# Third to fourth layer of a four-layer cross-attention kernel: the joined weight turns at the head of each drained pair, the next token load ahead of the last store, the output-weight split ahead of a norm

## The edit

There are three parts. In body 8 of L2, the joined slot of a pair is done before the pair's own work, on TensorE, ScalarE and VectorE, and no longer behind it. The load of L3's batch 1 (tokens and context) is issued between the two stack steps at the head of L2's body 9, and no longer after L2's last store. In body 0 of L3, the statistics of the norm of batch 1 stand in step 2, and no longer in step 1 ahead of the split of wo.

```diff
--- before.py
+++ after.py
@@ -375,6 +375,18 @@
             for g in range(2):
                 stack_step(sp, 0, 0, None, False, g)
 
+    def load_next(sp, v, vf, u):
+
+        since(sp, "pe_T", ahead(v, u))
+        if has_ln:
+
+            since(sp, "dve_xn", vf * TT + TT)
+        if EARLY and v < 2:
+            sp.wait_ge(prev.sem["out_st"], 32 if v == 0 else 16 * NB)
+        sp.dma_start(xin[:], rows_of(x_in, vf + 1)).then_inc(sem["x_in"], 16)
+        if not SPLIT:
+            sp.dma_start(cin[:], rows_of(ctx_in, vf + 1)).then_inc(sem["c_in"], 16)
+
     def sync_join(sp, part):
 
         if part == 0:
@@ -393,8 +405,9 @@
             since(sp, "w_lo", 2 * KC)
             load_weight(sp, 3)
         else:
-            for g in range(2):
-                stack_step(sp, 0, 0, None, False, g)
+            stack_step(sp, 0, 0, None, False, 0)
+            load_next(sp, 0, 0, 0)
+            stack_step(sp, 0, 0, None, False, 1)
 
     def stack_step(sp, v, vf, vb, B, g):
 
@@ -473,16 +486,8 @@
             if ph.joined and v == NB + 1:
                 ph.joined.sync_join(sp, 2)
 
-            if N:
-                since(sp, "pe_T", ahead(v, u))
-                if has_ln:
-
-                    since(sp, "dve_xn", vf * TT + TT)
-                if EARLY and v < 2:
-                    sp.wait_ge(prev.sem["out_st"], 32 if v == 0 else 16 * NB)
-                sp.dma_start(xin[:], rows_of(x_in, vf + 1)).then_inc(sem["x_in"], 16)
-                if not SPLIT:
-                    sp.dma_start(cin[:], rows_of(ctx_in, vf + 1)).then_inc(sem["c_in"], 16)
+            if N and not (EARLY and not SPLIT and v == 0):
+                load_next(sp, v, vf, u)
             if SPLIT and F:
                 if v == 0:
                     sp.wait_ge(prev.sem["pe_O"], NB * TT)
@@ -694,6 +699,8 @@
                 sa = back_step(vf, vb, g, 2)
                 sp_ = back_step(vf, vb, g, 3)
                 for p in range(NPAIR):
+                    if ph.joined and v == NB:
+                        ph.joined.scalar_join(act, g, p)
                     if F and p == NPAIR - 1 and not (EARLY and v == 0 and g < 2):
                         high_qk(act, vf, g)
                     if B and p == NPAIR - 1:
@@ -725,8 +732,6 @@
                                         Pb[:, t, h], ps[:, B_A + t, (h % 2) * S:(h % 2 + 1) * S], ACT.Exp,
                                         bias=negmax[:, t, h:h + 1], accum_out=sums[:, sa[1], t, h:h + 1])
                             last.then_inc(sem["act_exp"], 1)
-                    if ph.joined and v == NB:
-                        ph.joined.scalar_join(act, g, p)
                 if ph.joined and v == NB + 1 and g < 2:
                     ph.joined.scalar_join(act, g)
                 for j in late_weights(v, g):
@@ -848,7 +853,7 @@
         def body(v, vf, vb, vo, u):
             F, B, O, N = front(v), back(v), outp(v), nxt(v)
             for g in range(STEPS):
-                if has_ln and N and g == 1:
+                if has_ln and N and g == (2 if EARLY and v == 0 else 1):
                     norm_stats(dve, vf + 1)
                 if has_ln and N and g == 2:
 
@@ -863,6 +868,8 @@
                 sa = back_step(vf, vb, g, 2)
                 sp_ = back_step(vf, vb, g, 3)
                 for p in range(NPAIR):
+                    if ph.joined and v == NB:
+                        ph.joined.vector_join(dve, g, p)
                     if sp_ is not None:
 
                         n = unit(sp_[0], sp_[1], 2 * p + 1)
@@ -895,8 +902,6 @@
                                 nc.vector.tensor_reduce(negmax[:, t, 2 * p:2 * p + 2],
                                                         ps[:, B_A + t, :].rearrange("p (h s) -> p h s", h=2),
                                                         AX_X, ALU.max, negate=True).then_inc(sem["dve_max"], 1)
-                    if ph.joined and v == NB:
-                        ph.joined.vector_join(dve, g, p)
                 if O and g in (1, 2):
                     add_output(v, u, vo, g - 1)
                 if F and g == 3:
@@ -1130,6 +1135,8 @@
                 sa = back_step(vf, vb, g, 2)
                 sp_ = back_step(vf, vb, g, 3)
                 for p in range(NPAIR):
+                    if ph.joined and v == NB:
+                        ph.joined.tensor_join(pe, g, p)
                     if F and not (EARLY and v == 0 and g < 2):
                         qk_product(pe, g, 2 * p, 2 * NPAIR - 1)
                     if B:
@@ -1196,8 +1203,6 @@
                             if SPLIT:
                                 since(pe, "cv_in", vf * 16 + 16)
                         token_product("V", 0, cTv, wv, NK, part)
-                    if ph.joined and v == NB:
-                        ph.joined.tensor_join(pe, g, p)
                 if B and g < 3:
                     turn_outputs(v, u, vb, g)
                 for j in late_weights(v, g) if W_T else ():
```

## What the kernel has to compute

```python
# L2: scores + mask, softmax, values, output projection, residual, layer norm
q = hidden_state @ Wq + bq; k = enc @ Wk + bk; v = enc @ Wv + bv
attn = softmax(einsum('bkgld,bksd->bkgls', q, k) * scale + mask)
out = einsum('bkgls,bksd->bkgld', attn, v).reshape(b, l, H) @ Wo + bo
x = out + hidden_state
return (x - mu) * rsqrt(var + EPS) * gamma + beta
...
# L3 (weights are used as W.T, which is why the kernel turns them on TensorE)
kv = layer_norm(audio_kv, ln_gamma, ln_beta)
q = h @ Wq.T; k = kv @ Wk.T; v = kv @ Wv.T      # 16 heads of 32
h = h + tanh(gate) * (softmax(q @ k.T * scale, masked) @ v) @ Wo.T
```

## The kernel as it stood

| | |
|---|---|
| time, median of 3 runs | 1837.09 us (1836.71 to 1840.97) |
| profiled execution: own time / span | 1841.49 / 1839.7 us |
| PE busy over the span | 1708.9 us, 93% |
| DVE, ACT busy over the span | 1041.1 us (57%), 946.5 us (51%) |
| PE busy, granted clock, 1390 to 1420 us (body 8 of L2) | 23.48 of 30 us, 1.00 |
| the same, 1435 to 1450 us (body 9 of L2) | 15.00 of 15 us, 0.89 |
| the same, 1450 to 1465 us | 1.10 of 15 us, 0.68 |
| the same, 1465 to 1480 us (body 0 of L3, steps 2 and 3) | 11.67 of 15 us, 0.64 |
| the same, 1480 to 1495 us | 14.07 of 15 us, 1.00 |
| wq, wk, wv quarters on PE (L1036): waits for VectorE's splits | 2.8, 0.5, 2.8 us |

### One profiled run, no edit

How to read it: one execution, slowest core, us unless ns; L and a number is a source line. 1 busy time by engine, 2 the same in 40 slices (tenths; PEclk the granted TensorE clock), 3 DMA queues, 4 the chain that set the end, 5 groups by cost and what they waited for, 6 DMA issues and landing times.

```text
span 1839.7 us, 34463 instructions
## 1 busy us (share of the span) xinstructions
PE 1708.9 (93%) x11793; PEld 1399.4 (76%) x11793; DVE 1041.1 (57%) x2905; ACT 946.5 (51%) x2459; POOL 288.7 (16%) x254
## 2 busy tenths in 40 slices
PE   4999999989999999999989999999997599999997
PEld 4777777768888888899877777777775478788875
DVE  5666666754432322234457788778776466666663
ACT  3666666564222223222346777767765256665563
POOL 3111111330421211010000011011111411111100
PEclk9999999999999999999989999999999799999999
DMA  7555555653110103124654444455433445555542
GB/s 243 180 179 185 183 183 183 195 172 120 46 52 29 40 32 118 46 92 160 222 167 131 131 124 95 129 146 147 110 77 109 130 152 155 171 160 160 160 145 80
DMA packets 129442, 245.42 MB, mean 133 GB/s; under 512 B 12653, under 2 KB 47946, under 8 KB 125258
## 3 DMA queue, kind: packets, MB, share of 16 engines
q1 hardware_dynamic: 129354, 244.25, 43.0%
HBM read 170.74 MB, written 73.47 MB: 133 GB/s over the span
## 4 chain that ended last, share of the span: by engine, by line
PE 80%; DVE 10%; ACT 5%; issue 3%; DMA 1%; POOL 1%; SPq 0%; DVEq 0%; ACTq 0%; POOLq 0%
PE ps L1146 13%; PE ps L1021 13%; PE ps L1081 12%; PE ps L1558 9%; PE ps L1541 9%; PE ps L1116 7%; PE ps L1180 4%; PE ps L1947 2%; PE ps L1909 2%; ACT l_Pb L721 2%; PE ps L1000 2%; DVE l_E L779 1%; DVE l_negmax L895 1%; PE ps L1930 1%; PE ps L1232 1%
## 5 line engine op out<-in xcount | busy, mean ns | idle before, releaser
L724 ACT ACTIVATE l_Pb<-ps,l_negmax 128x256 f32<-128x256 f32 x512 | 235.6, 473 | 221.5 <-DVE l_negmax L895 221.5
L870 DVE COPY l_PTb<-ps 128x512 f32<-128x512 f32 x256 | 176.2, 688 | 271.6 <-PE ps L1146 271.2
L1146 PEld LDWEIGHTS ps<-ident,l_Pb 128*128 128x128 f32 x2048 | 227.9, 144 | 107.2 <-issue 94.4
L1146 PE MATMUL ps<-ident,l_Pb 128*128 128x128 f32 x2048 | 288.3, 285 | 2.0 <-DVE l_PTb L870 1.0
L721 ACT ACTIVATE l_Pb<-l_Pb,l_negmax 128x256 f32<-128x256 f32 x512 | 218.3, 497 | 105.6 <-DVE l_negmax L890 105.2
L1021 PE MATMUL ps<-l_xT,l_wq 128*128 128x256 f32 x1152 | 215.3, 308 | 17.3 <-DVE l_xT L763 7.6
L709 ACT ACTIVATE l_PTb<-ps 128x512 f32<-128x512 f32 x256 | 151.5, 592 | 73.9 <-PE ps L1146 71.7
L1021 PEld LDWEIGHTS ps<-l_xT,l_wq 128*128 128x128 f32 x1152 | 166.2, 197 | 30.1 <-DVE l_E L779 13.0
L890 DVE CUSTOM_DVE_ANT_0 l_Pb<-ps,l_maskN 128x256 f32<-128x256 f32 x512 | 186.9, 419 | 0.3 <-issue 0.2
L1558 PE MATMUL ps<-mlp_w,mlp_gT 128*128 128x512 f32 x768 | 186.9, 391 | 0.0
L1541 PE MATMUL ps<-mlp_xT,mlp_w 128*128 128x512 f32 x768 | 183.5, 390 | 0.0
(11 more groups left out here) (182 smaller groups left out, 2408.7 us busy)
## 6 DMA issues: line engine op xcount, KB each, us to landing
split<-l_E SPq DMA_DIRECT2D x64, 512.0 KB, 2.6
l_st<-split SPq DMA_DIRECT2D x128, 256.0 KB
l_st<-split SPq DMA_DIRECT2D x128, 128.0 KB
hidden<-l_xo SPq DMA_DIRECT2D x24, 512.0 KB, 3.4
l_xin<-hidden SPq DMA_DIRECT2D x24, 512.0 KB, 4.5
l_xres<-hidden SPq DMA_DIRECT2D x24, 512.0 KB, 4.9
l_qst<-split SPq DMA_DIRECT2D x96, 128.0 KB, 3.6
l_cin<-in_ctx SPq DMA_DIRECT2D x16, 512.0 KB, 6.9
```

What stands on the lines that cost most here:

```text
L724: last = nc.scalar.activation(Pb[:, t, h], ps[:, B_A + t, (h % 2) * S:(h % 2 + 1) * S], ACT.Exp, bias=negmax[:, t, h:h + 1], accum_out=sum ...
L870: nc.vector.tensor_copy(PTb[:, sp_[1] % 2, 1, 2 * p:2 * p + 2, :], ps[:, B_PT + 1, :].rearrange("p (h s) -> p h s", h=2)).then_inc(sem["dv ...
L1146: last = nc.tensor.transpose(ps[:, B_PT + kt, hh * S + t * P:hh * S + (t + 1) * P], Pb[:, t, 2 * p + hh, kt * P:(kt + 1) * P], ident[:])
```

## Timing with the edit

New time over old: 0.9953, so close to no change.

The changed kernel takes 1830.88 us (median of 8 runs, 1826.94 to 1834.16), the one before 1839.88 us (8 runs). The ratio is 0.9953 with a 95% interval of 0.9944 to 0.9963, so by the ratio it is 8.6 us faster (6.8 to 10.3); the two medians are 9.0 us apart. The profiled execution took 1830.85 us, with a span of 1829.1 us.

What follows compares the result with a forecast made beforehand. TensorE (93% busy) was taken to bound the kernel, except at the handover from third to fourth layer, held by a store-load-norm-split chain. Terms: -9.5 - 1.0 + 0.7 = -9.8 us, giving 1827.3 us, range 1821.5 to 1832.5.

Steps and rivals of the forecast that it cites:

- the term from the clock: At the L2 to L3 handover, a shorter stand of TensorE gives back about 1 us of the stretch at clock 0.64.
- 9.5 us from an earlier first maximum: At L3's start, the first maximum comes at about 1459.1 us instead of 1468.57, 9.5 us earlier.
- 0.7 us lost in the drained body: Joined slots at the head: the first holds its pair's work about 4 us, most returns, 0.7 us counted lost.
- The load in by 1455 us: Between the stack steps, the next tokens and context load goes out at about 1447 us, in by 1455.
- The split of wo to 1454.7, the first scores 13 us earlier: Output weights' split needs only VectorE, free at 1451.94, ends about 1454.7; first scores start some 13 us earlier.
- The root behind the last scaling holds the first maximum until 1459.1: GpSimd's root follows the last scaling, ending 1456.96; root and norm (about 0.9, 1.0 us) hold the maximum until about 1459.1.
- The way in which it could have ended slower: ScalarE-VectorE split round trip (0.6 + 0.69 us) at 14 head slots costs 18 us against 9.5: 1845.6 us; slower, chance 0.04.

## Review

### Why the prediction was right, but for the term from the clock

The forecast was 1827.3 us, 9.8 us less, as the sum of 9.5 us from an earlier first maximum (VectorE's row maximum of L3's first scores, for which the exponentials wait), 1.0 us from TensorE's clock, and 0.7 us lost in the drained body (body 8 of L2, which projects nothing of its own). Measured were 8.6 us less (6.8 to 10.3), at 1830.88 us. Of the 3.6 us between the two times, 2.8 come from the starting point: the forecast subtracted from 1837.09 us, the median of the first 3 runs of the kernel before, and 8 runs have 1839.88.

**The main cause: the context load no longer waits for the last store.** SyncE issues loads and stores in program order, and the load of L3's next tokens and context stood behind the store of L2's last batch, which waits for four scalings on GpSimd. In the trace of the kernel before, the three go out one behind the other, and the last scaling ends at 1456.96 us:

```profile
1456.98 0.41 SPq L519 DMA_DIRECT2D hidden<-l_xo  x1
1457.51 0.40 SPq L483 DMA_DIRECT2D l_xin<-hidden  x1
1457.95 0.88 SPq L485 DMA_DIRECT2D l_cin<-in_ctx  x1
```

With the load alone moved ahead, between the two stack steps (each stores split query and key operands and loads them back stacked), and nothing else changed, the kernel was 8.5 us faster (6.1 to 10.8): the whole measured gain. With the load moved by only 2.4 us, together with the norm's order, it was 3.7 us faster (2.0 to 5.3). The trace of the changed kernel shows the first maximum of L3 8.02 us behind L2's last norm, instead of 17.63. The Trainium skill says the same of where the wait lies ("DMA: Bandwidth & Descriptors", Anatomy of one DMA): a semaphore wait is done by the issuing sequencer ahead of dispatch. The trace agrees: the context load was issued at 1457.95 us, 1.0 us behind the end of the last scaling, although the first two stores, the only ones that it needs, were issued at 1093.38 and 1150.62 us.

**The load in by 1455 us: right.** The statistics began at 1454.18 us without a wait. The context landed 6.5 us after its issue at 1447.56. The margin is small: with the load and the norm's order as in the change and the slots behind their pairs, it landed 7.15 us after its issue, and the statistics waited 1.17 us for it. The early load has a price of its own, which nothing in the profile waited for: the second stack step's loads, which wait for its store, went out 7.24 us behind that store (1448.13 to 1455.37) instead of 5.59.

**The split of wo to 1454.7, the first scores 13 us earlier: right, and worth little by itself.** The scores began at 1454.32 us, 13.4 us earlier. With the norm's order alone changed, the wait of 16.63 us ahead of the first scores fell to 3.53, a wait of 11.99 us appeared ahead of the second group, and the kernel was 0.7 us faster, which cannot be told from nothing (2.4 us faster to 0.9 slower). The forecast had this right, since it took its term not from TensorE's wait but from the first maximum, behind the norm on VectorE.

**The root behind the last scaling holds the first maximum until 1459.1: right.** GpSimd's scaling ended at 1456.69, the root at 1457.63, the norm went on VectorE from 1457.74, the first maximum from 1458.65. Taken from L2's last norm it came 9.61 us earlier, against 9.5 forecast.

**1.0 us from the clock: this step missed.** The granted clock from 1450 to 1465 us was 0.68 before and 0.70 after; the short TensorE stand of 3.53 us was followed by a second one of 4.42, through which the granted clock was 0.50, and the work behind the second stand ran as slowly as before: the eight query products took 2.08 us in both traces, at a granted clock of 0.50 in both, and the eight transposes behind them 1.68 us before and 1.82 after. The products before, then the second stand and the products after:

```profile
1472.56 2.08 PE L1021 MATMUL ps<-l_xT,l_wq 128*128 128x256 f32 x8 [0.48 <-DVE l_E L779]
```

```profile
1460.45 1.71 PE L1187 MATMUL ps<-l_st 97*128 97x256 f32 x4 [4.42 <-ACT l_Pb L731]
...
1462.64 2.08 PE L1026 MATMUL ps<-l_xT,l_wq 128*128 128x256 f32 x8 [0.48 <-DVE l_E L784]
```

From the first maximum to the third context load it took 21.24 us before and 21.48 after. The term was 0.2 us lost in the traces, not 1.0 won. The Trainium skill has two levels for this clock, 1.2 GHz when idle and 2.4 GHz when busy ("TensorE: Matmul & The Clock Gate", What's actually happening); the trace agrees, the same eight products taking 2.08 us before (granted clock 0.50 while they ran, which is 1.2 GHz) and 1.22 us with the load alone moved (1.00, which is 2.4 GHz).

**0.7 us lost in the drained body: neither shown nor refuted.** With the joined slots (the turns and splits of L3's tokens and weights) at the head of their pairs and nothing else changed, the stretch from the first token load to L2's last norm was 0.66 us longer (73.81 against 73.15), but two further kernels with the slots where they were had 73.57 and 73.64 us there, and the timed difference was -0.4 us (-2.0 to +1.3), which holds the 0.7 as well as nothing. That the first slot's wait is mostly given back, as the forecast said, shows in the traces before and after the whole change, each measured from the issue of the first token load. The exponentials of the last pair of step 0 come 4.7 us later (15.75 against 11.09), those of the last pair of step 1 3.1 later (33.23 against 30.18), and VectorE's output sum 0.8 later (33.81 against 33.01), since it stands no longer behind a split. The turns of wk did begin earlier, as forecast (32.26 against 34.61), but the lead was gone at the first wv turn, 0.6 later than before (45.48 against 44.89). In the whole change's own trace the stretch was 2.26 us longer. Most of that excess need not come from the order: of four more kernels with the slots where they were, two had 74.24 and 74.40 us, the others 73.57 and 73.64. The two longer ones are those with the early load, but that load goes out 72 us into the stretch, and they were late long before it. There the granted clock was 0.50 for some 3 us from 50 us on, while the last wv quarters were turned, a serial chain (8.3 to 8.4 us from the first turn to the last split's start, against 7.7 in the shorter ones), and again from 57 to 60 us. In the trace of the whole change it was 0.50 from 50 to 60 us, and in the kernel before only from 57 to 60, in L3's first products, where the twelve query products took 2.67 us.

The way in which it could have ended slower, a round trip of ScalarE and VectorE added on each of 14 slots, did not happen: it would have cost 18 us, and the slots alone moved the time by -0.4 us (-2.0 to +1.3). With a split behind its pair or ahead of the next one, the round trip lies between the exponentials of the one and the maxima of the other either way: those of the last three wq pairs stay 4.24 us apart in both traces.

What stays open: whether the slots at the head are a small gain or a small loss, and whether the norm's order adds anything to the early load (8.5 us with the load alone, 8.1 with both). Both effects are inside their intervals, and the moments of the clock's falls move the stretches by as much.

### What to carry to other kernels

Ask of a load not when its data are needed, but what stands ahead of it in the program order of its issuing engine: here a store that waited for another engine's last pass held a load that needed nothing of it, and moving one issue by nine microseconds (8.8 against L2's last norm) gave 8.5 of the 8.6 us. Do not book the wait that the profile shows on the busiest engine: follow it one consumer further (13.1 of 16.63 us went away ahead of the first scores, and 11.99 came back ahead of the second). And compare traces from a common event close to the change, since these two were 2.57 us apart long before it.

### What the hardware showed unasked

TensorE's clock can hide a difference of order. With the load alone moved, TensorE stood 9.13 us in one piece ahead of the scores, the first maximum came 1.7 us later than with both load and norm moved (10.13 against 8.46 us behind L2's last norm), and the following work then ran at the full clock sooner: 19.67 against 21.77 us to the third context load. This is one trace of each, and the timed medians (1831.78 and 1831.67 us) agree with it. The order of the work does not set that moment: in the kernel before and in the one with the slots alone, which have the same order there behind a stand of 16.6 us, the eight query products begin 4.82 us behind the first scores as here, and they took 2.08 us against 1.22.

The same 12 query products at L3's begin took 1.70 to 2.67 us in seven kernels, and the stretch from the first token load to L2's last norm, with the slots where they were, took 73.15 to 74.40 us in five traces, the longer ones being those in which the clock fell while the wv quarters were turned. A term of one microsecond from the clock is not to be had from a single trace.
